# Unread TensorE products that become zeros added to a bank, allowed in more places, and transposes counted as two passes

## The diff under test

The unread products take other operands: the stationary one is the bf16 identity, the moving one a column of zeros repeated 512 times, and the result is added to the bank (`start=False`) instead of overwriting it. The contents of a bank survive that, so it may hold a running sum or a value that is still to be read, as long as no other engine is reading it at the time; a step now names a bank and any number of reads that have to be over. With this the steps of the scans, linear attention, experts, gla, attentions and local layers name more places. In the clock model a transpose counts as two passes of the array, where it counted as four. No other product or data movement changes; the order of instructions is again drawn up by the model.

The diff, cut to its core:

```diff
@@ -110,6 +110,7 @@
     out["causal"] = (d >= 0).astype(float)[:, 0:P]
     out["band32"] = ((d >= 0) & (d < 32)).astype(float)[:, 0:P + 32]
     blocks = np.arange(8)[:, None]
+    out["zero"] = np.zeros((P, 2))
     out["row_ones"] = np.ones((3, TOKENS))
     out["own_block"] = (k // 32 == q % 64 // 8).astype(float)
     out["block_of_query"] = (k // 32 == blocks).astype(float)
...
@@ -279,14 +280,13 @@
         self.ends, self.at, self.known = [[0.0] * 4 for _ in range(4)], 0.0, 0.0
         self.span, self.used, self.clock = 0, collections.Counter(), 0.5
-    def spend(self, out, src, took):
+    def spend(self, out, src, took, passes):
         if self.free != self.known:
             self.at = max(self.at, self.free)
         span = int(self.at / self.SPAN)
         while self.span < span:
             self.clock = 1.0 if self.used.pop(self.span, 0.0) >= self.ENOUGH * self.SPAN else 0.5
             self.span += 1
-        passes = 4 if src.dtype == F32 else 1
         end = int((self.at + took / self.clock) / self.SPAN)
         work = passes * cols(out) / 2.4 * src.shape[0] * out.shape[0] / P / P
         for i in range(span, end + 1):
...
@@ -302,7 +302,10 @@
     def matmul(self, out, lhsT, rhs, start=True, stop=True, **kw):
         n, m = cols(out), lhsT.shape[-1]
-        self.spend(out, rhs, max(4 * n / 2.4, 2 * m / 1.2) + 15 if rhs.dtype == F32 else max(n / 2.4, m / 2.0) + 5)
+        if rhs.dtype == F32:
+            self.spend(out, rhs, max(4 * n / 2.4, 2 * m / 1.2) + 15, 4)
+        else:
+            self.spend(out, rhs, max(n / 2.4, m / 2.0) + 5, 1)
         return self.engine.matmul(out, lhsT, rhs, start=start, stop=stop, **kw)
     def keep_time(self):
...
@@ -313,12 +316,12 @@
             self.at = max(self.at, self.free)
         return self.used[int(self.free / self.SPAN)] < self.WANTED * self.SPAN
-    def keep_clock(self, bank, moving):
-
-        self.matmul(bank, moving[:, 0:P], moving)
+    def keep_clock(self, bank, some, zeros):
+
+        self.matmul(bank, some, zeros, start=False, stop=False, skip_group_check=True)
     def transpose(self, out, src, ident):
-        self.spend(out, src, 130)
+        self.spend(out, src, 130, 2)
         return self.engine.transpose(out, src, ident)
...
@@ -502,16 +505,16 @@
     def keep_clock(self, until, going):
+
         e = self.engines["pe"]
         until -= (until - e.free) * self.LEFT
         for p in going:
-            for bank, after in p.free_banks if p.engine == "pe" else ():
-                if any(k not in self.value or self.value[k][2] > e.free for k in (after, (0, "masks"))):
-                    continue
-                while e.free + e.keep_time() < until and e.needed():
-                    e.wait_ge(*self.value[after][:2])
-                    e.wait_ge(*self.value[0, "masks"][:2])
-                    e.keep_clock(bank, self.moving)
+            for bank, *read in p.free_banks if p.engine == "pe" else ():
+                if all(k in self.value and self.value[k][2] <= e.free for k in read):
+                    while e.free + e.keep_time() < until and e.needed():
+                        for k in read:
+                            e.wait_ge(*self.value[k][:2])
+                        e.keep_clock(bank, *self.keep)
     def step(self, p, going):
         self.now = p.engine
...
@@ -724,7 +727,8 @@
             last.then_inc(*self.post("dt", bt))
             for n in range(N + 1):
                 if n < N:
-                    e.wait_ge(*(yield self["softplus", "delta_raw", bt] if n == 0 else self["cmul", bt, n - 1]))
+                    free = ((self.a, self["acc", bt, 0]),) if n > 1 else ()
+                    e.wait_ge(*(yield self["softplus", "delta_raw", bt] if n == 0 else self["cmul", bt, n - 1], None, *free))
                     e.matmul(self.b[:, 0:T], over(self.m["row_of_32"][:, N + n:N + n + 1], [6 * N, P]), self.bc).then_inc(*self.post("spread", bt, n))
                 if n:
                     e.wait_ge(*(yield self["cmul", bt, n - 1]))
...
@@ -920,14 +924,15 @@
             e.matmul(self.b[:, 0:P], self.state if chunk else w["state0"], self.q[:, here], skip_group_check=True)
             for g in range(4):
                 rows = slice(32 * g, 32 * g + 32)
-                e.wait_ge(*(yield self["one_head", t, g]))
+                open_b = self.b, self["masked", t - 1, 3] if t else self["token", "v_tok"]
+                e.wait_ge(*(yield self["one_head", t, g], None, open_b))
                 if g:
                     e.wait_ge(*(yield self["masked", t, g - 1]))
                 elif t:
                     e.wait_ge(*(yield self["masked", t - 1, 3]))
                 e.matmul(self.a, self.k[:, here], self.qm[g % 2].rearrange("p a b -> p (a b)")).then_inc(*self.post("scores", t, g))
-                e.wait_ge(*(yield self["masked", t, g]))
-                e.wait_ge(*(yield self["spread_v", t]))
+                e.wait_ge(*(yield self["masked", t, g], None, open_b))
+                e.wait_ge(*(yield self["spread_v", t], None, open_b))
                 for j in range(4):
                     last = e.matmul(self.b[rows, 0:P], self.vm[:, j, rows], self.st[:, j, :], start=False, skip_group_check=True)
                 last.then_inc(*self.post("intra", t, g))
...
@@ -1264,7 +1269,7 @@
             step, j = divmod(i, self.IN_STEP)
             if j == 0 and step:
                 e.wait_ge(*(yield self["o", self.last_of(step - 1)]))
-            e.wait_ge(*(yield self["gelu", i]))
+            e.wait_ge(*(yield self["gelu", i], None, (self.b, self["token", "blocks", 3])))
             w2, at = self.weights(self.ORDER[i])[:, self.w2], self.out_at(i)
             for t in range(n):
                 last = e.matmul(self.b[:, at:at + P], self.h[i % 2][:, t * P:(t + 1) * P], w2[:, t * P:(t + 1) * P], start=(t == 0), stop=(t == n - 1))
...
@@ -1501,11 +1506,12 @@
             if i:
                 e.wait_ge(*(yield self["state", "read_out", i - 1]))
             e.matmul(self.a, here, self.rows["k"]).then_inc(*self.post("spread", "spread_k", i))
-            e.wait_ge(*(yield self["state", "kv", i]))
+            open_b = self.b, self["normed", "x"]
+            e.wait_ge(*(yield self["state", "kv", i], None, open_b))
             e.matmul(self.a, here, self.rows["g"]).then_inc(*self.post("spread", "spread_g", i))
-            e.wait_ge(*(yield self["scanned", i]))
+            e.wait_ge(*(yield self["scanned", i], None, open_b))
             e.matmul(self.a, here, self.rows["q"]).then_inc(*self.post("spread", "spread_q", i))
-            e.wait_ge(*(yield self["state", "read_out", i]))
+            e.wait_ge(*(yield self["state", "read_out", i], None, open_b))
             e.matmul(self.b, w["Wo"], self.h, start=(i == 0), stop=(i == n - 1)).then_inc(*self.post("out", i))
     def act(self, e):
...
@@ -1594,7 +1600,7 @@
         self.used = mark
         self.rest = self.take(2, COLS)
         self.parts = self.take_bf16(2 * 3 * COLS).rearrange("p (q i n) -> p q i n", i=3, n=COLS)
-        self.half_b = self.b[:, TOKENS:2 * TOKENS]
+        self.half_b, self.b_read = self.b[:, TOKENS:2 * TOKENS], {}
     def pe(self, e):
         w, last_unit = self.w, self.UNITS - 1
...
@@ -1665,9 +1671,9 @@
     def pe_maxima(self, e, u, i):
         n, a = self.STACK + (8 if self.masked else 0), v2(self.a, TOKENS)
         if u:
-            e.wait_ge(*(yield self["exp", u - 1, i]))
+            e.wait_ge(*(yield self["exp", u - 1, i], None, (self.b, *self.b_read.values())))
         elif i:
-            e.wait_ge(*(yield self["maxima", "max", u, i - 1]))
+            e.wait_ge(*(yield self["maxima", "max", u, i - 1], None, (self.b, self["parts", "rest", 1], self["token", "v_tok"])))
         for t in range(2):
             last = e.matmul(a[:, t, :], self.q_rows[u % 2][0:n, i, t * P:(t + 1) * P], self.k_rows[u % 2][0:n, i, :])
         last.then_inc(*self.post("maxima", "max_scores", u, i))
...
@@ -1705,6 +1713,7 @@
                 last = e.matmul(self.b[32 * j:32 * j + 32, 0:TOKENS], self.v_wide[:, at:at + 32],
                                 self.pt[j][:, c * TOKENS:(c + 1) * TOKENS], start=(c == 0 and not self.masked), skip_group_check=True)
         last.then_inc(*self.post("pv", u, s))
+        self.b_read["values"] = self["o_sums", u, s]
     def pe_turn(self, e, u, s, before):
         e.wait_ge(*(yield self["o_sums", u, s]))
...
@@ -2211,18 +2225,21 @@
             last = e.matmul(self.b[32 * j:32 * j + 32, P:2 * P], self.v[:, 2 * bt + 1, g, :], self.pt[2][:, j * P:(j + 1) * P], start=False,
                             skip_group_check=True)
         last.then_inc(*self.post("pv", kind, n, 1))
+        self.b_read["values"] = self["o_sums", kind, n]
     def pe_turn(self, e, kind, n):
         e.wait_ge(*(yield self["o_sums", kind, n]))
         for q in range(2):
             last = e.transpose(self.half_b[:, q * P:(q + 1) * P], self.o_sums[:, q * P:(q + 1) * P], self.c["ident"])
```

(22 more changed lines are left out.)

## What the kernel has to compute

```python
def _layernorm(x, axis=-1, eps=1e-05):
    m = jnp.mean(x, axis=axis, keepdims=True)
    v = jnp.var(x, axis=axis, keepdims=True)
    return (x - m) / jnp.sqrt(v + eps)

    x = L0_attn_a_x
    x = x + _L0_attn_a_ref(_layernorm(x), ...)  # selective scan
    x = x + _L0_ffn_ref(_layernorm(x), ...)     # experts, gelu
    x = x + _L0_attn_b_ref(_layernorm(x), ...)  # linear attention with convolutions
    x = x + _L0_ffn_ref(_layernorm(x), ...)
    x = x + _L1_attn_a_ref(_layernorm(x), ...)  # gated linear attention (gla)
    x = x + _L1_ffn_ref(_layernorm(x), ...)     # local attention and a gated MLP
    x = x + _L1_attn_b_ref(_layernorm(x), ...)  # attention from a latent
    x = x + _L1_ffn_ref(_layernorm(x), ...)
    x = x + _L2_attn_a_ref(_layernorm(x), ...)  # selective scan
    x = x + _L2_ffn_ref(_layernorm(x), ...)     # experts, swiglu
    x = x + _L2_attn_b_ref(_layernorm(x), ...)  # masked attention
    x = x + _L2_ffn_ref(_layernorm(x), ...)
    x = x + _L3_attn_a_ref(_layernorm(x), ...)  # block attention
    x = x + _L3_ffn_ref(_layernorm(x), ...)     # slots
    x = x + _L3_attn_b_ref(_layernorm(x), ...)  # causal and windowed attention
    x = x + _L3_ffn_ref(_layernorm(x), ...)
    return x
```

## Where the time went without the edit

| what | value |
|---|---|
| median of 3 runs | 3790.11 us (3784.01 to 3793.6) |
| the profiled execution's own time | 3778.3 us |
| its span | 3777.0 us |
| mean granted TensorE clock, share of full speed | 0.922 |
| PE busy | 3173.1 us (84%), 18995 matmuls |
| DVE busy | 2569.4 us (68%) |
| ACT busy | 2220.4 us (59%) |
| POOL busy | 1504.1 us (40%) |

### One profiled run, no edit

One profiled execution on the slowest core, in us unless ns is written; L12 is line 12 of the kernel. 1 busy time (PEld: TensorE's weight loads), 2 busy tenths in 40 slices (PEclk: granted clock), 3 DMA queues, 4 the chain that ended last, 5 costly groups with the idle time before them and its releaser, 6 DMA issues. The chain is left out here.

```text
span 3777.0 us, 53645 instructions
## 1 busy us (share of the span) xinstructions
PE 3173.1 (84%) x18995; PEld 1865.0 (49%) x18995; DVE 2569.4 (68%) x6180; ACT 2220.4 (59%) x4841; POOL 1504.1 (40%) x1308
## 2 busy tenths in 40 slices
PE   2667789999899898988989878887888889888887
PEld 0234446765654554445455333454656657445334
DVE  3887976576788777666777899888544554556543
ACT  2445534543766675566766666575666747665653
POOL 1554655343544643224464575564222121211120
PEclk8798899999999999999999899898998989888986
DMA  5122213321200001210100111233434333331220
GB/s 207 45 81 61 83 55 94 97 67 49 77 26 1 1 24 43 50 37 20 48 1 1 32 31 33 84 117 94 120 96 128 100 102 111 100 78 24 50 49 6
DMA packets 193604, 238.34 MB, mean 63 GB/s; under 512 B 36984, under 2 KB 154168, under 8 KB 191288
## 3 DMA queue, kind: packets, MB, share of 16 engines
q1 hardware_dynamic: 169016, 157.43, 14.9%
q0 software_dynamic: 24320, 77.47, 6.9%
HBM read 183.61 MB, written 53.74 MB: 63 GB/s over the span
## 5 line engine op out<-in xcount | busy, mean ns | idle before, releaser
L346 ACT ACTIVATE scratch<-psum 128x512 f32<-128x512 f32 (+6 forms) x1812 | 841.2, 494 | 837.0 <-PE psum L306 665.3
L306 PE MATMUL psum<-scratch 128*128 128x128 f32 (+16 forms) x8016 | 956.7, 327 | 140.3 <-ACT scratch L346 35.1
L357 POOL TENSOR_TENSOR scratch<-scratch 128x512 f32<-128x512 f32 (+3 forms) x536 | 688.7, 1298 | 783.3 <-PE psum L306 239.9
L346 ACT ACTIVATE scratch<-scratch 128x255 f32<-128x255 f32 (+8 forms) x1368 | 619.9, 480 | 439.8 <-DVE scratch L369 217.8
L306 PEld LDWEIGHTS psum<-scratch 128*32 128x32 f32 (+9 forms) x8016 | 601.5, 149 | 534.1 <-issue 217.8
L306 PE MATMUL psum<-scratch,w_constants 128*128 128x512 f32 (+2 forms) x848 | 448.2, 621 | 24.3 <-ACT scratch L346 18.7
L369 DVE TENSOR_TENSOR_SCAN scratch<-scratch 128x512 f32<-128x512 f32 x256 | 422.1, 1650 | 34.3 <-POOL scratch L357 33.3
L357 DVE TENSOR_TENSOR scratch<-scratch,psum 128x512 f32<-128x512 f32 (+2 forms) x532 | 308.9, 586 | 158.7 <-PE psum L306 110.8
L322 PE MATMUL psum<-w_constants,scratch 128*128 128x128 f32 (+2 forms) x1880 | 322.7, 293 | 65.7 <-POOL scratch L357 31.4
L306 PE MATMUL psum<-scratch,w_early 128*128 128x256 f32 (+11 forms) x912 | 302.6, 469 | 65.3 <-DVE scratch L357 36.0
L377 DVE TENSOR_REDUCE scratch<-psum 128x2 f32<-128x512 f32 (+2 forms) x336 | 224.5, 676 | 192.1 <-PE psum L306 190.4
(11 more groups left out here) (106 smaller groups left out, 4261.6 us busy)
## 6 DMA issues: line engine op xcount, KB each, us to landing
scratch<-b_out SPq DMA_DIRECT2D x80, 384.0 KB
slots_out<-scratch SPq DMA_DIRECT2D x112, 128.0 KB, 2.0
q_stack<-scratch SPq DMA_DIRECT2D x72, 192.0 KB, 2.6
scratch<-q_out SPq DMA_DIRECT2D x96, 96.0 KB
scratch<-slots_in SPq DMA_DIRECT2D x16, 512.0 KB
q_out<-scratch SPq DMA_DIRECT2D x40, 192.0 KB, 3.0
scratch<-slots_in SPq DMA_DIRECT2D x16, 448.0 KB
scratch<-q_stack SPq DMA_DIRECT2D x24, 288.0 KB
```

What stands on the lines that cost most here:

```text
L306: return self.engine.matmul(out, lhsT, rhs, start=start, stop=stop, **kw)
L346: return self.engine.activation(out, src, function, **kw)
L357: return self.engine.tensor_tensor(out, a, b, op)
```

## Measured

Change in run time: +0.52%.

The changed kernel takes 3797.05 us (median of 15 runs), the kernel before 3776.76 us (median of 15, the three of the table ahead among them): a ratio of 1.0052, 95% interval 1.0038 to 1.0066. It is slower by half a per cent, where 0.5% faster was forecast.

What follows compares the result with a forecast made beforehand. The prediction took TensorE to bound most of the kernel; 24 us gained from the faster clock, less 5 us for overrunning unread products, gave net 19 us, 3790 to 3771 us, range 3715 to 3820.

Steps and rivals of the forecast that it cites:

- What bounds the kernel: Whole span: TensorE, busy 84%, is the limit in most slices; VectorE only in the second scan and its experts.
- the last slices: End of the kernel, clock falling to 0.67: no new places; the last four slices' share, about 140 us, is left out.
- The number of products: TensorE's unread products, 643 before: 400 to 600 more, 130 to 200 us of busy time, nearly all where TensorE waits.
- The forecast that the head gets no new places: Start of the kernel: no new places for unread products, as the slots layer acting there is already covered.
- The gain of the clock: TensorE: 120 of 445 us within reach move to 2.4 GHz, saving 48 us, of which half, 24 us, is kept.
- The 5 us for overruns: TensorE's queue: one in ten of 500 unread products overruns the modelled wait, delaying real work by some 0.1 us.
- A new order of instructions moves this by tens of us either way: Whole kernel: a caveat after the net 19 us, that reordering could shift the time by tens of us.
- The sum: Whole kernel: 24 us of clock gain less 5 us of overruns, net 19 us, 3790 to 3771.
- The forecast's way to the other side: TensorE's queue: 300 extra products and their waits delay real work by 0.1 to 0.2 us each, giving 3830 us.
- Zeros hold the clock less well: Rival on TensorE's clock, 5%: products of zeros hold it less well than those of mask values, about 3880 us.

## Looking back

### Why the prediction was wrong

The forecast was 3771 us (3715 to 3820) against 3790, faster. Measured were 3797.05 us against 3776.76 us, a ratio of 1.0052. The direction was wrong; the range held the time.

The main cause: the change alters the clock model by which the builder of the program orders the steps of the four streams, and the order that came out leaves the fourth stream, the last to end, behind. With the order of the kernel before and everything else of the change kept, the kernel took 3764.28 us against 3777.77 us (ratio 0.996). With the order of the changed kernel and everything else of before, it took 3824.02 us (1.0118). So the order costs about 1.2% with the old products and 0.9% with the new ones (1.0052 / 0.996 = 1.0092), and the products give back 0.4% to 0.7%. That the order costs the time is shown by these two runs. That it does so through the last stream's lonely end is what the traces suggest: every slow order has a tail of 124 or 125 us, but no run changed the tail alone, and one kernel with a tail of 61 us (the new places without the new count) took only 3760.8 us.

**What bounds the kernel: right for most of it, wrong for the end.** The forecast took TensorE as the limit, and left the last slices out as a part where the change does nothing. There the loss shows. In the changed kernel the last stream runs alone for 125 us instead of 22; in these 127 us TensorE is busy 73.4 us, at a granted clock of 0.54, nearly all at the lower level of 1.2 GHz. Before, the last stream's lonely stretch was 22 us. The Trainium skill, page "TensorE: Matmul & The Clock Gate", Part 1, says that "the default state is throttled, and activity releases the throttle"; this trace agrees, with 1.00 in the crowded stretch from 1322 to 2077 us (0.96 before) and 0.54 in the lonely one. How much of the tail's cost is the lower clock and how much the idle time was not measured apart.

**The number of products: right at the low end.** The forecast was 400 to 600 more; 397 came (643 to 1040), and their busy time went from 213.5 to 331.2 us, 118 us, a little under the 130 to 200 forecast.

**The forecast that the head gets no new places: wrong.** In the first 200 us the kernel before has one unread product and the changed one 84:

```profile
L306 PE MATMUL psum<-bf_masks x1: 390/390/390, 122.3 to 122.3; 128*128 128x512 bf16 x1
...
L309 PE MATMUL psum<-bf_masks x84: 377/378/631, 81.8 to 199.5; 128*128 128x512 bf16 x84
```

The first 189 us, in the kernel before and in the old order with the new products:

```profile
0.00:189.00 189.00, 88.73 (x182) 30.45 (x183) 108.03 (x126) 60.82 (x124) 69.80 (x45) 0.83 0.35 126
...
0.00:189.00 189.00, 96.34 (x268) 36.79 (x272) 114.59 (x132) 64.44 (x130) 75.02 (x48) 0.96 0.36 126
```

The clock there goes from 0.83 to 0.96, which is 2 x 0.13 x 189 = 49 us moved to the higher level, half of all that moved in this order. It bought little: TensorE is busy for only half of the head, and layer ends near 875 and near 1388 us come 6 and 5 us earlier.

**The gain of the clock: right in size.** The forecast was that 120 us of TensorE's time would go from 1.2 to 2.4 GHz and bring 24 us, less 5 us for products that overrun their waits. In the old order the granted clock rose from 0.922 to 0.935, which is 589 us at the lower level reduced to 2 x 0.065 x 3766 = 490 us, so 99 us; the time fell by 13.5 us net, where 19 were forecast. The 5 us for overruns were not measured apart. In the order of the changed kernel the new products took the time from 3824.02 to 3797.05 us, 27 us. That the net gain came out near the forecast is in part luck: half of the moved time lies in the head, where the forecast saw no new places and where it bought little.

**The step that failed: "A new order of instructions moves this by tens of us either way".** The sum then gave the order no term, as if its mean were nothing. In this change the order costs 33 us with the new products (3797.05 against 3764.28 us) and 46 us with the old ones (3824.02 against 3777.77). "Tens of us" was the right size, but the term belonged in the sum. The order of the kernel before is a good draw: adding two columns of zeros that nothing reads to the packed masks, which only changes modelled times by some nanoseconds, made the kernel take 3845.73 us against 3777.77 us (1.0172). Of the four other orders that ran, two were slow by 1.2% and 1.7% with nearly the old products. One was even (1.0008). One, with the new places and the old count, took 3760.8 us (0.9949), which is hardly better than the old order with new products (0.996). None was clearly better than the old order. By these four draws, which are few, a new order costs 0.7% or some 27 us on the mean, more than the 19 us that were forecast as the net gain. And the term could have been read before any run: in the model's own times the last stream is alone for 24 us before, 124 us in the changed kernel, 124 with the two columns, 59 with the new places alone and 27 with the new count alone, where the traces show 22, 125, 125, 61 and 27.

**The forecast's way to the other side: wrong.** It named added products and waits that stand ahead of real work. Kept in the old order, as many products (1040) with their waits made the kernel faster by 0.4%. The slower outcome came from the order.

**Zeros hold the clock less well (given 5%): did not happen.** With the old order and places and zeros added to the bank as the only change, the kernel took 3772.85 us against 3777.77 us (0.9963 to 1.0006) at a clock of 0.921.

**Transposes as two passes.** The Trainium skill, page "TensorE: Matmul & The Clock Gate", Part 4 on the transpose mode, says that a transpose does not count as busy in the same way as other products. No run here measures what a transpose counts. Counting two passes alone took 3782.68 us against 3779.93 us (0.9995 to 1.0022), no difference; with it, the kernel with the new places went from 0.9949 to 1.0052, as the model drew another order.

What stays open is which single choice put the fourth stream back. It ends its seventh layer at the same time as before, within 3 us, and its eighth 97 us later (2506.8 against 2409.7 us); with the two unread columns alone it ends the eighth 87 us later. In the same stretch the other streams draw level or ahead: the third is 33 us ahead at the end of its own eighth layer. No run changed single choices.

### What to carry to other kernels

Where a program's order comes from a greedy model, each edit that touches a modelled duration is two changes: its own effect, and a redraw of the order. Measure them apart by fixing the recorded order, and test the redraw with an edit that does nothing; here that edit was worth 1.7%, more than the change's whole effect either way. The order of a kernel tuned against the clock may be a good draw that an edit loses, as here, and when several streams share a core, look first at the ends of the streams, in the model before a run and in the trace after it. A longer stretch in which one runs alone shows at once that the balance has changed; whether that costs time has to be measured, since here 125 us alone went with slow kernels and 61 us with a fast one.

### What the runs showed of the hardware

Products of zeros, with the moving operand one column repeated 512 times and the result added to a bank, keep TensorE's granted clock like products of mask values: 0.921 against 0.922. They cost the same, too: the median record of one is 379 ns in both kernels. A single stream of small dependent steps leaves the clock low: 0.54, 0.55 and 0.53 in the lonely tails of three kernels (127, 129 and 125 us), of which the last row is

```profile
3724.00:3849.00 125.00, 72.17 (x296) 30.99 (x298) 31.77 (x96) 32.41 (x62) 9.22 (x8) 0.53 0.09 20
```

from the kernel with two unread columns.
